# Attention block on one core: the reads of the transposed squares are issued by ScalarE instead of the sync engine

**Profile.** The page is one execution under the profiler, slowest core; times in us unless marked ns, Lnnn a source line. Parts: engine busy times, 40 slices in busy tenths (PEclk is TensorE's granted clock), DMA queues, the critical chain, the costliest instruction groups (busy, mean ns, idle before and its releaser), DMA issues.

```text
span 3532.9 us, 40194 instructions
## 1 busy us (share of the span) xinstructions
PE 3047.2 (86%) x12864; PEld 2442.4 (69%) x12864; DVE 2034.6 (58%) x2581; ACT 1485.8 (42%) x2126; POOL 1929.0 (55%) x1130
## 2 busy tenths in 40 slices
PE   6889898898988888889888888879888898888986
PEld 5667676676766767767676776767667676676775
DVE  5665655656556565655646556465564655656552
ACT  4443434434344343433534434344343443434342
POOL 4564645646456464655646556365464655646554
PEclk9999999999999999999999999999999999999998
DMA  6767677686676777777677676776767767676675
GB/s 226 234 195 237 195 189 246 183 248 197 196 244 177 236 218 206 214 196 234 205 220 209 198 232 193 241 200 199 243 183 234 222 171 247 197 230 203 189 214 169
DMA packets 265782, 747.99 MB, mean 212 GB/s; under 512 B 18720, under 2 KB 18720, under 8 KB 257312
## 3 DMA queue, kind: packets, MB, share of 16 engines
q1 hardware_dynamic: 265488, 745.61, 71.1%
q10 hardware_dynamic: 144, 0.01, 0.0%
HBM read 437.27 MB, written 308.28 MB: 211 GB/s over the span
## 4 chain that ended last, share of the span: by engine, by line
PE 33%; DMA 29%; SPq 9%; POOL 9%; DVE 8%; issue 6%; ACT 5%; DVEq 0%; POOLq 0%; ACTq 0%
DMA turned<-squares_dram 27%; PE ring L762 14%; PE attended L762 10%; PE bank L762 9%; POOL turned L405 7%; SPq L293 5%; DVE blocks L612 3%; ACT turned_hi L491 3%; SPq L333 2%; POOL x_in L394 2%; DMA out_dram<-rows 2%; DVE neg_max L604 1%; SPq L329 1%; DVE k_lo L629 1%; ACT k_hi L478 1%
## 5 line engine op out<-in xcount | busy, mean ns | idle before, releaser
L405 POOL TENSOR_TENSOR turned<-turned,turned_hi 128x1024 fp32r<-128x1024 f32 x512 | 1223.9, 2422 | 489.7 <-ACT turned_hi L491 489.4
L399 POOL TENSOR_SCALAR probs<-probs,row_scale 128x1024 f32<-128x1024 f32 x512 | 575.9, 1126 | 1071.6 <-DVE row_scale L608 1068.6
L485 ACT ACTIVATE probs<-bank,neg_max 128x1024 f32<-128x1024 f32 x512 | 571.7, 1117 | 1212.4 <-DVE neg_max L604 1212.2
L762 PE MATMUL ring<-y_hi,w_now 128*128 128x512 f32 x3072 | 998.5, 400 | 89.6 <-DMA w_now<-w_split_dram 80.2
L762 PEld LDWEIGHTS ring<-y_hi,w_now 128*128 128x128 f32 x3072 | 595.1, 194 | 225.5 <-DMA w_now<-w_split_dram 81.6
L491 ACT ACTIVATE turned_hi<-turned 128x1024 fp32r<-128x1024 f32 x512 | 519.9, 1052 | 529.8 <-DMA turned<-squares_dram 526.9
L604 DVE TENSOR_REDUCE neg_max<-bank 128x1 f32<-128x1024 f32 x512 | 616.1, 1220 | 215.0 <-PE bank L762 198.3
L612 DVE STREAM_TRANSPOSE blocks<-probs 128x1024 f32<-128x1024 f32 x512 | 632.4, 1236 | 26.7 <-DMA squares_dram<-blocks 18.4
L762 PE MATMUL ring<-y_lo,w_now 128*128 128x512 f32 x1536 | 611.7, 398 | 0.0
L762 PE MATMUL attended<-turned_hi,v_hi 128*128 128x512 f32 x1024 | 428.0, 418 | 193.8 <-POOL turned L405 115.8
L762 PE MATMUL bank<-k_hi,q_hi 128*128 128x512 f32 x1024 | 423.1, 413 | 109.0 <-ACT probs L485 104.1
(11 more groups left out here) (57 smaller groups left out, 2905.6 us busy)
## 6 DMA issues: line engine op xcount, KB each, us to landing
squares_dram<-blocks SPq DMA_DIRECT2D x512, 512.0 KB, 6.1
turned<-squares_dram SPq DMA_DIRECT2D x256, 1024.0 KB, 10.6
w_now<-w_split_dram SPq DMA_DIRECT2D x62, 1536.0 KB, 12.0
x_in<-x_dram SPq DMA_DIRECT2D x64, 512.0 KB, 10.0
rows<-x_dram SPq DMA_DIRECT2D x128, 256.0 KB, 4.0
out_dram<-rows SPq DMA_DIRECT2D x128, 256.0 KB, 5.7
w_split_dram<-w_now SPq DMA_DIRECT2D x2, 1536.0 KB, 8.9
blocks<-w_qkv_dram SPq DMA_DIRECT2D x2, 768.0 KB, 8.1
```

The lines of the kernel that those rows point to most:

```text
L399: pool.tensor_scalar(probs[:, t, :], probs[:, t, :], row_scale[:, t:t + 1], 1.0, ALU.mult, ALU.mult).then_inc(probs_ready, 1)
L405: pool.tensor_tensor(turned[:, :, pair, :], turned[:, :, pair, :].bitcast(F32), turned_hi[:, :, pair, :].bitcast(F32), ALU.subtract).then_ ...
L485: act.activation(probs[:, t, :], scores_of(t), ACT.Exp, bias=neg_max[:, t:t + 1], accum_out=row_sum[:, t:t + 1]).then_inc(exp_ready, 1)
L762: done = nc.tensor.matmul(psum, left, right, start=(m == 0), stop=(m == final))
```

**Starting point.**

- time, median of 3: 3554.51 us (3551.95 to 3555.31)
- profiled execution, its own time: 3534.67 us
- profiled execution, span: 3532.9 us
- TensorE matmul busy: 3047.2 us (86%)
- VectorE busy: 2034.6 us (58%)
- GpSimd busy: 1929.0 us (55%)
- ScalarE busy: 1485.8 us (42%)
- DMA queue of all large transfers, share of 16 engines' span: 71.1%
- chain that ended last: reads of `turned` (DMA): 27%
- chain: TensorE into `ring`, `attended`, `bank`: 14%, 10%, 9%
- chain: GpSimd's low part of `turned`: 7%
- chain: sync engine at the writes of `blocks`: 5%
- read of `turned`, 256 of 1024 KB, issue to landing: 10.6 us
- write of `blocks`, 512 of 512 KB, issue to landing: 6.1 us
- TensorE waiting for VectorE's `k_lo` (two lines of the waits): 42.3 us and 33.6 us

**Computes.**

```python
mean = jnp.mean(x, axis=(1, 2, 3), keepdims=True)
var = jnp.var(x, axis=(1, 2, 3), keepdims=True)
y = (x - mean) / jnp.sqrt(var + EPS) * gn_weight[None, :, None, None] + gn_bias[None, :, None, None]
y = y.reshape(b, c, s).transpose(0, 2, 1)
q, k, v = map(heads, jnp.split(y @ qkv_w.T + qkv_b, 3, axis=-1))
attn = jax.nn.softmax(jnp.einsum('bhqd,bhkd->bhqk', q, k) * scale, axis=-1)
o = jnp.einsum('bhqk,bhkd->bhqd', attn, v).transpose(0, 2, 1, 3).reshape(b, s, c)
return x + (o @ out_w.T + out_b).transpose(0, 2, 1).reshape(b, c, h, w)
```

**Modification.** The two reads of a unit leave the sync engine's program and go into ScalarE's, with the same semaphores: for the first unit ahead of its splits, later the first read at the start of a step, ahead of the first two exponentials, and the second behind them, ahead of the copy of the attended bank. `act.dma_start` puts them on ScalarE's own queue. The rest of the sync engine's program stays in its order.

```diff
--- before.py
+++ after.py
@@ -199,7 +199,7 @@
         rows_ready = sem("rows_ready")
         dve_turn = sem("dve_turn")
         pool_turn = sem("pool_turn")
-        sp_turn = sem("sp_turn")
+        act_turn = sem("act_turn")
 
         staged = [blocks[:, :, :, :].rearrange("p g c n -> p (g c n)")[:, 0:PIECE],
                   blocks[:, :, :, :].rearrange("p g c n -> p (g c n)")[:, PIECE:2 * PIECE],
@@ -295,18 +295,8 @@
                         blocks[a * SQ:(a + 1) * SQ, :, :, :].rearrange("p g c n -> p g (c n)"),
                     ).then_inc(blocks_saved[n % 2], DMA_DONE)
 
-            def load_turned(i, n):
-                tiles = slice(i * TILES, (i + 1) * TILES)
-                sp.dma_start(
-                    turned[:, :, tiles, :].rearrange("p a c n -> p a (c n)").bitcast(F32),
-                    squares[n % 4, :, :, i * HALF:(i + 1) * HALF],
-                ).then_inc(turned_landed[i][n % 2], DMA_DONE)
-
             sp.wait_ge(blocks_ready, TILES)
             save_blocks(0)
-            sp.wait_ge(blocks_saved[0], SAVED)
-            load_turned(0, 0)
-            load_turned(1, 0)
             for n in (1, 2):
                 sp.wait_ge(blocks_ready, TILES * (n + 1))
                 save_blocks(n)
@@ -343,13 +333,6 @@
                             store(m, 0)
                         for m in range(CC):
                             load_rows(m, 0)
-                    if n < UNITS or not last:
-                        sp.wait_ge(blocks_saved[n % 2], saved_by(b, n))
-                        sp.sem_inc(sp_turn, 1)
-                        sp.wait_ge(attend_done, PAIRS * (UNITS * b + n - 1) + 2)
-                        load_turned(0, n)
-                        sp.wait_ge(attend_done, PAIRS * (UNITS * b + n))
-                        load_turned(1, n)
                     if n == 1:
                         load_weights(3, place.count(("vt", 1, 1)))
                     if n in (3, 5) and not last:
@@ -490,6 +473,17 @@
                 pair = slice(2 * i, 2 * i + 2)
                 act.activation(turned_hi[:, :, pair, :], turned[:, :, pair, :].bitcast(F32), ACT.Copy).then_inc(hi_ready, 1)
 
+            def load_turned(b, i, n):
+                act.wait_ge(blocks_saved[n % 2], saved_by(b, n))
+                act.sem_inc(act_turn, 1)
+                if n > 0:
+                    act.wait_ge(attend_done, PAIRS * (UNITS * b + n - 1) + 2 * (i + 1))
+                tiles = slice(i * TILES, (i + 1) * TILES)
+                act.dma_start(
+                    turned[:, :, tiles, :].rearrange("p a c n -> p a (c n)").bitcast(F32),
+                    squares[n % 4, :, :, i * HALF:(i + 1) * HALF],
+                ).then_inc(turned_landed[i][n % 2], DMA_DONE)
+
             def o_part(b, n):
                 act.wait_ge(attend_done, PAIRS * (UNITS * b + n + 1))
                 act.activation(in_query_order(o_hi, n), in_block_order(attended[:, :]), ACT.Copy).then_inc(o_hi_ready, 1)
@@ -512,6 +506,8 @@
                 exponential(1, t)
             for result in FIRST_RESULTS[-5:]:
                 high(FIRST, result)
+            load_turned(0, 0, 0)
+            load_turned(0, 1, 0)
             for i in range(PAIRS):
                 high_part(0, 0, i)
             for t in range(TILES):
@@ -527,9 +523,13 @@
                     scored = s + AHEAD < UNITS or not last
                     attends = s < UNITS or not last
                     split = [r for r in segment(s, last) if two_parts(r)]
+                    if attends:
+                        load_turned(b, 0, s)
                     if scored:
                         exponential(ahead, 0)
                         exponential(ahead, 1)
+                    if attends:
+                        load_turned(b, 1, s)
                     o_part(b, s - 1)
                     while split and split[0][0] == "tv":
                         high(place, split.pop(0))
```

**After the run.** The kernel now needs 5.0% less time.

| | before | after |
|---|---|---|
| time, median of 3 | 3554.51 us | 3374.5 us (3370.73 to 3383.16) |
| ratio to before | | 0.950 (95% interval 0.947 to 0.953) |
| profiled execution, its own time / span | 3534.67 / 3532.9 us | 3370.73 / 3368.9 us |

The kernel became 5% faster, 180 us. The profiled execution of before was 20 us shorter than the median of its timed runs, so the two spans differ by 164 us, and sums of waits are held against that. In the lines, `bank` holds the scores and `ring` the projections; both are in PSUM. Lines of the page after: busy times, the chain of waits by line, and two DMA issues.

The account below looks back on a forecast made before the run. TensorE was taken to bound the kernel, busy 3047.2 of 3532.9 us. Most of 193 us plus part of 76 us saved, 40 to 70 us coming back: about 190 us less, 3360 us, range 3260 to 3490 us.

Parts of the forecast that it names:

- the wait of TensorE for the read and split operand: TensorE idle ahead of the attended matmuls, on the operand split after a late read: most of about 193 us goes.
- The wait for the low part of k: TensorE's wait for k_lo behind the same splits: part of its 76 us goes.
- The price of the issue: On ScalarE, issuing the second read, some 2.2 us, delays the copy of the attended bank and later exponentials.
- the first split start 1.6 us earlier: After ScalarE's exponentials: the first split was expected to start 1.6 us earlier rather than 3.6 us.
- 40 to 70 us come back as waits for exponentials: TensorE's waits on exponentials delayed by ScalarE's issues: some 40 to 70 us come back.
- 190 us were forecast: Sum over the kernel of waits saved and waits coming back: about 190 us less.
- The feared other side: ScalarE's issues stall behind writes, 2.2 us on each of 128 units: 280 us back, about 3640 us; slower 0.12.

**Why the prediction was right.**

**The main cause, shown.** The gain comes from when the first read of a unit is issued, not from the queue or engine that issues it. Before, the sync engine stood in the issue of four writes for 4.8 us while half of the `turned` buffer was already free: the first read went out 5.4 to 5.7 us after its half was free, in units 2 to 7 of an image (counted from 0). After, it goes out 0.2 to 0.6 us after, save in unit 5 (8.6 us, where ScalarE's program has the next image's normalised input ahead of it; ScalarE gets to that unit's first split no later than before, 20.6 against 20.7 us after the half is free). With the reads left on the sync engine and only put in another order there, first read ahead of the write, the kernel took 3311.9 us, 0.934 of before: the whole of the change's gain (0.950) and more. With both reads on ScalarE but issued late, it took 3606 us, 1.017 of before: nothing of the gain was left. Not all of that loss need be lateness, since its trace also shows two reads of an image, each beside a weight load, that took 4 and 7 us longer to land than before.

**Where it acts.** The prediction took the wait of TensorE for the read and split operand, 193 us, as what can be gained. It fell by 156 us. The wait for the low part of k, which stands behind the same splits, fell from 75.9 to 3.1 us, nearly all where "part" was forecast.

**The price of the issue was mis-sized.** The prediction took 2.2 us for the issue of a read on ScalarE, from the sync engine's row, and let it delay the later exponentials; from this it had the first split start 1.6 us earlier instead of 3.6 us (3.6 less 2.2 is 1.4), and 40 to 70 us come back as waits for exponentials. Issue lines of the read (ns min/median/max), in the kernels before, after, and with the order changed on the sync engine alone:

```profile
L300 SPq DMA_DIRECT2D turned<-squares_dram x256: 517/1967/2484, 62.1 to 3498.8; - x128
```

```profile
L482 ACTq DMA_DIRECT2D turned<-squares_dram x256: 525/531/602, 69.5 to 3334.3; - x128
```

```profile
L300 SPq DMA_DIRECT2D turned<-squares_dram x256: 517/524/2187, 62.2 to 3272.5; - x128
```

On ScalarE an issue took 0.53 us. The sync engine's 1.9 to 2.4 us (means of the first and the second read, units 2 to 7) are those of reads directly behind four writes on the same queue: with the first read put ahead of the writes, it took 0.52 us there too. In unit 6, the third exponential starts 0.57 us later than before, counted from the end of the first half's matmuls (9.90 against 9.33 us, means of 13 batches); the wait for exponentials hardly moved (104.1 to 105.5 us), and the first split, counted the same way, starts 3.9 us earlier in unit 2, 3.5 us in unit 6 and 4.7 us in units 3 and 7.

**What came back came by other ways.** Not the exponentials but the load of weights at the end of an image took it (80.2 to 135.7 us), and the low part of q (4.9 to 72.0 us): 123 us in place of 40 to 70 us. For the first the sync engine's order counts again: the load stands behind stores and loads of rows, and with it put ahead of the loads of rows the kernel took 3295.6 us and the wait was 52.5 us. That order is as before, though; new is the first read of unit 1, which now goes out beside those stores and not behind the load, while the load goes out 1.9 us later and takes 1.7 us longer. The trace shows this, and no run tested it alone. The second is a cost of the separate queue, shown by a run. Before, a weight load stood behind the second read in one program order; now it starts 0.9 us ahead of it, and the read takes 14.0 us until its split starts. With that load held until the read had landed the read took 11.6 us, the wait was 24.4 us and the kernel took 3291.9 us; what is left above the 4.9 us of before stays open. That accounts for most of why the order alone, on one queue, beat the change by 63 us: there the weight load stayed behind the read, and the interval into unit 4 was 4.0 us shorter in each image. The Trainium skill, "DMA: Bandwidth & Descriptors", section "Issuing engines are not separate DMA queues", says that transfers run on the same 16 engines and interleave whoever issues them, and that several issuers save only issue time; the two runs agree, the second queue giving no gain of its own and the shared read taking 14.0 instead of 11.6 us.

**The sum.** Waits of TensorE: 156 us less ahead of `attended` and 73 us less for the low part of k, 123 us more for weights and the low part of q, net 105 us less with the exponentials. The rest of the 164 us between the two profiled spans is matmul busy time, 3047.2 to 2986.7 us, of which the prediction said nothing. Where a wait shrank the matmuls behind it became shorter on average, and where one grew, longer: rows of the page before and after (busy, mean ns of one | idle before).

```profile
L762 PE MATMUL attended<-turned_hi,v_hi 128*128 128x512 f32 x1024 | 428.0, 418 | 193.8 <-POOL turned L405 115.8
L762 PE MATMUL bank<-k_hi,q_hi 128*128 128x512 f32 x1024 | 423.1, 413 | 109.0 <-ACT probs L485 104.1
```

```profile
L762 PE MATMUL bank<-k_hi,q_hi 128*128 128x512 f32 x1024 | 436.2, 426 | 177.5 <-ACT probs L468 105.5
...
L762 PE MATMUL attended<-turned_hi,v_hi 128*128 128x512 f32 x1024 | 408.4, 399 | 37.3 <-POOL turned L388 37.2
```

Of the 12288 matmuls of 512 columns, 653 took over 0.5 us before and 495 after, about 0.63 us each where the others took 0.39; by an estimate from these numbers that is some 30 to 40 of the 60 us. Where the rest came from is not shown.

So the total of 3360 us, 14 us from the measured 3374.5 us, is right in its mechanism and partly by errors that offset each other: the waits gave net 105 us where 190 us were forecast, and 60 us of shorter matmuls, which the sum left out, make up most of the difference. The feared other side, ScalarE's issues stalling behind the writes by 2.2 us in each unit, did not arise: the longest issue took 0.602 us. Up to 2.1 us were lost ahead of ScalarE's copy only where both issues were put there together, late.

**What to carry to other kernels.**

An issuing engine's program is a queue of its own: look at what stands between the moment a buffer is free and the issue that fills it, and try another order in the same program before a second queue, since here the order alone took 6.6% off, and the early issue on a second queue 5%. When transfers move to another queue, list what their old place in the order had held back: here it let a weight load run into a critical read. Take the length of an issue from a transfer with nothing queued ahead of it, not from a row where it stands behind large writes.

**What the runs showed of the hardware.**

The issue of one 1024 KB read took 0.53 us on ScalarE's queue in the changed kernel, and 0.52 us on the sync engine where it stood ahead of the writes. Directly behind four writes of 512 KB on the same queue it took 1.9 to 2.0 us, and the read behind that one 2.3 to 2.4 us (means of units 2 to 7 in the kernel before). Close behind another read on ScalarE's queue it took 1.1 to 2.1 us (the same units, with both reads issued late).

Behind a long wait the trace shows TensorE at half its clock for some six microseconds. Windows of the changed kernel around the 9.07 us wait for weights that ends at 1562.1 us (busy, granted clock, DMA share, GB/s):

```profile
1548.00:1553.00 5.00, 5.00 (x23) 1.00 1.04 353
1562.00:1565.00 3.00, 2.90 (x7) 0.50 1.07 423
1565.00:1568.00 3.00, 3.00 (x9) 0.53 1.01 425
1568.00:1573.00 5.00, 5.00 (x23) 1.00 0.16 66
```

The granted clock is 1.00 (2.4 GHz) before, 0.50 and 0.53 (nearly all at 1.2 GHz) behind the wait, and 1.00 again from 1568 us: behind the wait three microseconds hold 7 matmuls, and five at the full clock hold 23. Such a wait, once removed, gives back more than its own length; the mean granted clock of the whole span does not show this (0.950 before, 0.944 after).
